# Layer norms of a recurrent and attention network: the inverse deviation on GpSimd as a power, instead of logarithm and exponential on ScalarE

### What is the reference?

```python
def _layernorm(x, axis=-1, eps=1e-05):          # the first norm, and the one ahead of the second half
    m = jnp.mean(x, axis=axis, keepdims=True)
    v = jnp.var(x, axis=axis, keepdims=True)
    return (x - m) / jnp.sqrt(v + eps)

def _ln(x, w, b):                               # twice in the recurrent part; the first one norms a normed tensor
    mu = jnp.mean(x, axis=-1, keepdims=True)
    var = jnp.mean((x - mu) ** 2, axis=-1, keepdims=True)
    return (x - mu) * lax.rsqrt(var + LN_EPS) * w + b

def _layer(x, ...):                             # twice for each batch
    ...
    x = x + o @ wo
    h = shift_token(x)
    mu = h.mean(-1, keepdims=True)
    var = h.var(-1, keepdims=True)
    h = (h - mu) / jnp.sqrt(var + 1e-05) * lg + lb
    h = h @ w1 + b1
    a, g = jnp.split(h, 2, axis=-1)
    h = a * jax.nn.gelu(g, approximate=False)
    x = x + h @ w2 + b2
```

### Which lines change?

The three functions on ScalarE that make inverse deviations are taken out, with their table loads. GpSimd makes them, as an add of eps and a `pow` with -0.5, both on 128x8 values, in the slots of the front part that ScalarE had used, and in each layer at the norm's place. The first norm's second deviation, for the norm of a normed tensor, was the exponential of a difference of two logarithms; it is now a product of two powers and the variance, with two multiplications on DVE.

```diff
--- before.py
+++ after.py
@@ -146,6 +146,8 @@
         log_b = sb("log_b", [P, NT])
         rstd = sb("rstd", [P, 2, NT])
         rstd2 = sb("rstd2", [P, NT])
+        minus_half = sb("minus_half", [P, NT])
+        eps_each = sb("eps_each", [P, NT])
 
         xn = sb("xn", [P, T])
         xn1 = sb("xn1", [P, T])
@@ -231,8 +233,8 @@
         mlp_loaded = sig("mlp_loaded", 32)
         out_sent = sig("out_sent", 16, raised=1)
 
-        ln0_stats, ln0_mv, ln0_logs, ln0_logd, ln0_rstd = (
-            sig("ln0_stats"), sig("ln0_mv"), sig("ln0_logs", 2), sig("ln0_logd"), sig("ln0_rstd", 2))
+        ln0_stats, ln0_mv, ln0_logs, ln0_rstd, ln0_again = (
+            sig("ln0_stats"), sig("ln0_mv"), sig("ln0_logs"), sig("ln0_rstd"), sig("ln0_again", 2))
         xn_t, hn_t = sig("xn_t"), sig("hn_t")
         xn_ps, hn_ps = sig("xn_ps"), sig("hn_ps")
         xn_c, h_c = sig("xn_c"), sig("h_c")
@@ -699,29 +701,8 @@
 
             act.wait_ge(ready0.sem, 1)
 
-            def rsqrt_of(k, turn, have, log, out):
-
-                tables(ACT.Ln)
-                act.wait_ge(have.sem, have.at(turn, 1))
-                fn(log_a[:, k, :], mv[:, k, :, 1], ACT.Ln, bias=cst("eps")).then_inc(log.sem, 1)
-                act.wait_ge(log.sem, log.at(turn, 1))
-                fn(rstd[:, k, :], log_a[:, k, :], ACT.Exp, scale=-0.5).then_inc(out.sem, 1)
-
             def block0(b):
-                yield
-                tables(ACT.Ln)
-                act.wait_ge(ln0_mv.sem, ln0_mv.at(b, 1))
-                fn(log_a[:, 0, :], mv[:, 0, :, 1], ACT.Ln, bias=cst("eps")).then_inc(ln0_logs.sem, 1)
-
-
-                fn(log_b[:, :], mv[:, 0, :, 1], ACT.Ln, bias=cst("eps_sq"), scale=1.0 + EPS).then_inc(ln0_logs.sem, 1)
-                act.wait_ge(ln0_logs.sem, ln0_logs.at(b, 1))
-                fn(rstd[:, 0, :], log_a[:, 0, :], ACT.Exp, scale=-0.5).then_inc(ln0_rstd.sem, 1)
-                yield
-                yield
-                act.wait_ge(ln0_logd.sem, ln0_logd.at(b, 1))
-                fn(rstd2[:, :], log_b[:, :], ACT.Exp, scale=0.5).then_inc(ln0_rstd.sem, 1)
-                for _ in range(4):
+                for _ in range(7):
                     yield
                 act.wait_ge(hn_ps.sem, hn_ps.at(b, 1))
                 fn(halves(h_pad[:, 1:T + 1]), both(6), ACT.Identity, bias=v("ln1_b"), scale=v("ln1_w")).then_inc(h_c.sem, 1)
@@ -793,7 +774,6 @@
                     yield
                 yield
                 yield
-                rsqrt_of(0, b, ln2_mv, ln2_log, ln2_rstd)
                 yield
                 yield
                 yield
@@ -815,7 +795,6 @@
                 for _ in range(7):
                     yield
 
-                rsqrt_of(0, b, ln3_mv, ln3_log, ln3_rstd)
                 for _ in range(3):
                     yield
                 act.wait_ge(y_ps.sem, y_ps.at(b, 1))
@@ -926,7 +905,6 @@
 
                 act.wait_ge(y_mid.sem, y_mid.at(li, 1))
                 fn(h_s[64:P, 1:T], y[64:P, 0:T - 1], ACT.Copy).then_inc(shifted2.sem, 1)
-                rsqrt_of(1, li, lnl_mv, lnl_log, lnl_rstd)
                 next(aside, None)
                 act.wait_ge(mlp_loaded.sem, mlp_loaded.at(li, 32))
                 for c in range(2):
@@ -973,6 +951,8 @@
             for n, s in enumerate((out_sent, out_done, wo_ps, y_done)):
                 nc.vector.memset(seed[:, n:n + 1], 0.0).then_inc(s.sem, 1)
             nc.vector.memset(v_att[:, :, D:D + 1], 1.0)
+            nc.vector.memset(minus_half[:, :], -0.5)
+            nc.vector.memset(eps_each[:, :], EPS)
             nc.vector.memset(p_win[:, :, :, 0:2 * P - KEYS], 0.0).then_inc(setup.sem, 1)
             dve.wait_ge(w_in.sem, 16 * 19)
             nc.vector.tensor_copy(mask[:, :], work[:, 0:P + 2 * KEYS])
@@ -1018,15 +998,16 @@
                 moments(0, b, lambda i: x_in[:, i, :], ln0_stats, ln0_mv)
                 yield
                 yield
-                dve.wait_ge(ln0_logs.sem, ln0_logs.at(b, 2))
-                tt(log_b[:, :], log_a[:, 0, :], log_b[:, :], ALU.subtract).then_inc(ln0_logd.sem, 1)
-                yield
-                yield
                 dve.wait_ge(ln0_rstd.sem, ln0_rstd.at(b, 1))
+                tt(log_b[:, :], log_a[:, 0, :], rstd[:, 0, :], ALU.mult).then_inc(ln0_again.sem, 1)
+                dve.wait_ge(ln0_again.sem, ln0_again.at(b, 1))
+                tt(rstd2[:, :], rstd2[:, :], log_b[:, :], ALU.mult).then_inc(ln0_again.sem, 1)
+                yield
+                yield
                 normalise(0, xn_tt, lambda i: x_in[:, i, :]).then_inc(xn_t.sem, 1)
                 nc.vector.tensor_copy(h_pad[:, 0:1], v("ts")).then_inc(hpad0.sem, 1)
                 yield
-                dve.wait_ge(ln0_rstd.sem, ln0_rstd.at(b, 2))
+                dve.wait_ge(ln0_again.sem, ln0_again.at(b, 2))
                 dve.wait_ge(xn_t.sem, xn_t.at(b, 1))
                 for i in range(NT):
                     last = ts_(hn_tt[:, i, :], xn_tt[:, i, :], rstd2[:, i:i + 1], None, ALU.mult)
@@ -1339,14 +1320,36 @@
         def _(pool):
             add = nc.gpsimd.tensor_tensor
 
+            pool.wait_ge(ready0.sem, 1)
+
+            def inverse_deviation(k, turn, have, added, done):
+
+                pool.wait_ge(have.sem, have.at(turn, 1))
+                add(log_a[:, k, :], mv[:, k, :, 1], eps_each[:, :], ALU.add).then_inc(added.sem, 1)
+                pool.wait_ge(added.sem, added.at(turn, 1))
+                add(rstd[:, k, :], log_a[:, k, :], minus_half[:, :], ALU.pow).then_inc(done.sem, 1)
+
             def block0(b):
-                for _ in range(71):
+                yield
+                pool.wait_ge(ln0_mv.sem, ln0_mv.at(b, 1))
+                add(log_a[:, 0, :], mv[:, 0, :, 1], eps_each[:, :], ALU.add)
+                nc.gpsimd.tensor_scalar(log_b[:, :], mv[:, 0, :, 1], 1.0 + EPS, EPS * EPS, ALU.mult, ALU.add).then_inc(ln0_logs.sem, 1)
+                pool.wait_ge(ln0_logs.sem, ln0_logs.at(b, 1))
+                add(rstd[:, 0, :], log_a[:, 0, :], minus_half[:, :], ALU.pow)
+                add(rstd2[:, :], log_b[:, :], minus_half[:, :], ALU.pow).then_inc(ln0_rstd.sem, 1)
+                for _ in range(62):
+                    yield
+                inverse_deviation(0, b, ln2_mv, ln2_log, ln2_rstd)
+                for _ in range(8):
                     yield
                 for j in range(4):
                     pool.wait_ge(kc_relu.sem, kc_relu.at(b, j + 1))
                     add(relus[j][:, 0:T], relus[j][:, 0:T], relus[j][:, 0:T], ALU.mult).then_inc(kc_sq.sem, 1)
                     yield
                     yield
+                for _ in range(7):
+                    yield
+                inverse_deviation(0, b, ln3_mv, ln3_log, ln3_rstd)
 
             def layer_part(li, aside):
                 for i in range(JOBS):
@@ -1366,7 +1369,9 @@
                             ALU.mult).then_inc(p_norm.sem, 1)
                     if n % 8 in STEP_SLOTS:
                         next(aside, None)
-                for _ in range(TAIL_SLOTS):
+                next(aside, None)
+                inverse_deviation(1, li, lnl_mv, lnl_log, lnl_rstd)
+                for _ in range(TAIL_SLOTS - 1):
                     next(aside, None)
 
             def batch(b, aside):
```

More of the change, by code:

```diff
@@ L1020, in block0 @@
                 yield
-                dve.wait_ge(ln0_logs.sem, ln0_logs.at(b, 2))
-                tt(log_b[:, :], log_a[:, 0, :], log_b[:, :], ALU.subtract).then_inc(ln0_logd.sem, 1)
+                dve.wait_ge(ln0_rstd.sem, ln0_rstd.at(b, 1))
+                tt(log_b[:, :], log_a[:, 0, :], rstd[:, 0, :], ALU.mult).then_inc(ln0_again.sem, 1)
+                dve.wait_ge(ln0_again.sem, ln0_again.at(b, 1))
+                tt(rstd2[:, :], rstd2[:, :], log_b[:, :], ALU.mult).then_inc(ln0_again.sem, 1)
                 yield
                 yield
-                dve.wait_ge(ln0_rstd.sem, ln0_rstd.at(b, 1))
                 normalise(0, xn_tt, lambda i: x_in[:, i, :]).then_inc(xn_t.sem, 1)
```

### What did one profiled run look like?

How to read it: one execution, slowest core, us unless ns; L and a number is a source line. 1 busy time by engine, 2 the same in 40 slices (tenths; PEclk the granted TensorE clock), 3 DMA queues, 4 the chain that set the end, 5 groups by cost and what they waited for, 6 DMA issues and landing times.

```text
span 3752.7 us, 48261 instructions
## 1 busy us (share of the span) xinstructions
PE 3152.2 (84%) x15856; PEld 1704.8 (45%) x15856; DVE 2072.1 (55%) x4981; ACT 1854.4 (49%) x3937; POOL 854.7 (23%) x804
## 2 busy tenths in 40 slices
PE   3588897988878899788988889888897988979897
PEld 1254453544535445444444444444454544535444
DVE  3346465565546565475654746546465565554554
ACT  2237454464535555355543655437454374543443
POOL 0013130231302223032230313213131131302231
PEclk7798998989989999889999899998998989989999
DMA  1000000100000000100001000010000100000000
GB/s 50 0 29 1 23 1 1 35 1 23 1 32 4 3 21 1 35 1 18 7 1 35 1 20 4 1 35 1 23 1 1 35 1 23 1 1 29 18 7 6
DMA packets 25402, 49.95 MB, mean 13 GB/s; under 512 B 3888, under 2 KB 20656, under 8 KB 22832
## 3 DMA queue, kind: packets, MB, share of 16 engines
q1 hardware_dynamic: 25136, 46.58, 3.7%
HBM read 42.38 MB, written 4.19 MB: 12 GB/s over the span
## 4 chain that ended last, share of the span: by engine, by line
PE 63%; DVE 15%; ACT 14%; issue 5%; POOL 2%; SPq 0%; ACTq 0%; DVEq 0%; DMA 0%; POOLq 0%
PE ps L552 10%; PE ps L342 7%; PE ps L502 6%; PE ps L598 5%; PE ps L611 5%; PE ps L654 4%; PE ps L583 4%; ACT p_win L698 3%; PE ps L627 3%; DVE top_s L1255 3%; PE ps L558 3%; PE ps L547 2%; PE ps L514 2%; PE ps L348 2%; PE ps L660 2%
## 5 line engine op out<-in xcount | busy, mean ns | idle before, releaser
L698 ACT ACTIVATE p_win<-ps,neg_top,rn_q 128x192 f32<-128x192 f32 x1024 | 514.1, 508 | 530.3 <-DVE neg_top L1259 530.0
L1365 POOL TENSOR_TENSOR p_win<-p_win,rden 128x384 f32<-128x384 f32 x512 | 437.1, 854 | 936.6 <-DVE rden L1272 936.6
L1355 POOL TENSOR_TENSOR big<-work 128x512 f32<-128x512 f32 x128 | 163.0, 1274 | 1676.2 <-DVE work L1243 1675.9
L552 PE MATMUL ps<-h_s,layer_w 128*128 128x512 f32 x1024 | 488.4, 601 | 4.0 <-ACT h_s L698 4.0
L1255 DVE TENSOR_REDUCE top_s<-ps 128x2 f32<-128x384 f32 x512 | 284.3, 555 | 320.9 <-PE ps L583 316.7
L598 PE MATMUL ps<-const,p_win 128*128 128x128 f32 x1920 | 329.8, 293 | 137.2 <-ACT work L698 95.9
L1243 DVE SCALAR_TENSOR_TENSOR work<-ps,lvec,rotary_table 128x512 f32<-128x512 f32 x512 | 359.7, 741 | 19.7 <-PE ps L552 5.9
L611 PE MATMUL ps<-work,v_win 128*64 128x128 f32 x3840 | 332.8, 290 | 20.4 <-DVE ff L1277 20.4
L598 PEld LDWEIGHTS ps<-const,p_win 128*128 128x128 f32 x1920 | 208.4, 145 | 270.5 <-POOL p_win L1365 196.7
L583 PE MATMUL ps<-big 64*128 64x192 f32 x2048 | 329.2, 401 | 0.0
L552 PEld LDWEIGHTS ps<-h_s,layer_w 128*128 128x128 f32 x1024 | 185.7, 190 | 202.6 <-issue 195.9
(11 more groups left out here) (210 smaller groups left out, 4750.9 us busy)
## 6 DMA issues: line engine op xcount, KB each, us to landing
layer_w<-in_layers SPq DMA_DIRECT2D x16, 1536.0 KB, 7.1
mlp_w<-in_mlps SPq DMA_DIRECT2D x16, 533.0 KB, 5.6
x_in<-in_x SPq DMA_DIRECT2D x8, 512.0 KB, 4.6
out<-work SPq DMA_DIRECT2D x8, 512.0 KB, 3.8
rotary_table<-in_table SPq DMA_DIRECT2D x1, 2048.0 KB, 10.0
front_w<-in_front SPq DMA_DIRECT2D x1, 1408.0 KB, 5.7
work<-in_mask SPq DMA_DIRECT2D x1, 256.0 KB, 4.6
lvec<-in_lvecs SPq DMA_DIRECT2D x16, 6.5 KB, 6.0
```

Of the source, the lines that this page charges most:

```text
L552: mm(ps[:, kind, :], wqk[:, kind, hp, :], cols, start=True, stop=True).then_inc(qk4_ps.sem, 1)
L698: return nc.scalar.activation(out, in_, func, **more)
L1365: add(p, p, rden[:, (n - 1) % 4, :].rearrange("p (e u) -> p e u", u=1).broadcast_to((P, 2, KEYS)), ALU.mult).then_inc(p_norm.sem, 1)
```

### What were the times without the change?

| | |
|---|---|
| time, median of 3 (lowest, highest) | 3753.73 us (3753.34, 3761.25) |
| the profiled execution's own time | 3754.52 us |
| its span | 3752.7 us |
| TensorE busy | 3152.2 us, 84% |
| VectorE (DVE) busy | 2072.1 us, 55% |
| ScalarE (ACT) busy | 1854.4 us, 49% |
| GpSimd (POOL) busy | 854.7 us, 23% |
| chain that ended last, by engine | PE 63%, DVE 15%, ACT 14%, issue 5%, POOL 2% |
| ScalarE's table loads | 150 at L698 (192.4 us), 83 at L693 (106.5 us) |

### What did the forecast say?

TensorE was taken to wait at the layer norms' chains. 9 us lost (nine exposed norms 7, first batch's front part 2) less 8 gained from table loads made about 1 us over 3753.7: 3755 us, between 3742 and 3782.

### What happened to the run time?

New time over old: 1.0041, so close to no change.

The changed kernel takes 3773.72 us (median of 6 runs, 3768.24 to 3777.52) against 3758.91 us (6 runs) for the kernel before on the same chips. The ratio is 1.0041, with a 95% interval of 1.0029 to 1.0054: slower by 0.4%, some 15 us. The profiled execution has a span of 3772.1 us against 3752.7 us; the profile before belongs to one of the shortest executions of that kernel, so the 19.4 us between the two spans are more than the medians differ by.

The account below looks back on a forecast made before the run.

Parts of the forecast that it names:

- The hop of a layer's norm: Last DVE aggregate to first normalisation in a layer: 1.4 us with add and power on GpSimd, 0.8 us more than before.
- From the hop to the time: Norms inside the layers: nine stay exposed and lose 7 us; in seven second layers another norm's normalisation hides the longer hop.
- the prediction's own case for a power of 3 us: If the power takes 3 us, twelve exposed hops and part of the hidden seven cost over 35 us, 3782 us net.
- The tables: Seven first layers: without Ln both loads go; the Gelu reload before v_c's Gelu, 1.28 us each, gains 8 us.
- The front part of the first batch: The three norms of the first batch's front part add about 2 us.
- The front parts inside the loop: No cost counted here: waits that block the engine's order move from ScalarE to GpSimd, which is mostly idle.
- The prediction's strongest case on the other side: Power as short as the add: exposed hops grow hardly 0.2 us, 2 us lost, ScalarE relief brings more: 3745 us.

### Why was the prediction right in its range and wrong in its sum?

The prediction gave 3755 us, some 1 us more than before, within 3742 to 3782. Measured were 3773.72 against 3758.91 us, ratio 1.0041 (1.0029 to 1.0054). The time lies in the range, which was 40 us wide; the difference was forecast at 1 us where 15 were measured, and the terms of the sum were wrong in both directions. That the range holds is luck as far as the sum goes: what made the kernel slower, the norms of the front parts, stood in it with 2 us.

**The main cause.** It is the power on GpSimd, some 1.65 us for 128x8 values, in the norms of the front part, above all in the first norm, where two of them stand one behind the other in front of DVE. With every power replaced by a multiplication of 0.20 us, all else as changed, the kernel took 0.9993 of the time before (0.9983 to 1.0002). With the powers in the front parts alone it took 1.0045 (1.0028 to 1.0062), the whole loss; with the first norm's alone 1.0035 (1.002 to 1.0049); with those in the layers alone 0.9984 (0.9974 to 0.9994), less than before. No run had the front parts' norms on GpSimd without the power and the layers' norms on ScalarE, so how much of the loss is the move itself and not the power is not measured apart.

**The hop of a layer's norm: 1.4 us estimated, 2.05 us measured.** The prediction put the whole path from the last aggregate to the first normalisation at 1.4 us against 0.61 before. The add was as short as it thought (0.20 us), the power longer. It named rightly which hops are exposed: nine grew by 1.44 us, and seven, where another norm stands in DVE's order, by 0.16 us.

**From the hop to the time: 7 us lost forecast, nothing measured.** This step failed. In the kernel with GpSimd in the layers alone the stretches of projection and norm grew by 12.2 us, but its time was 0.16% less than before: 8.5 us came back in the MLPs behind the norms. TensorE falls to the clock of 1.2 GHz (granted 0.50) while it waits for the norm, and runs its transposes and first MLP matmuls at that. When the wait is 1.4 us longer, more of that time passes while it has nothing to do. In the last batch, where no table load went away between norm and MLP, the wait, the transposes and the first seven MLP matmuls stood like this before (first fence) and after (second), with the granted clock behind the busy times:

```profile
3716.00:3721.80 5.80, 1.09 (x8) 0.86 (x8) 3.65 (x22) 0.82 (x3) 0.00 (x0) 0.91 0.00 0
3721.80:3724.00 2.20, 1.96 (x8) 1.44 (x9) 1.30 (x5) 0.78 (x1) 0.00 (x0) 0.50 0.00 0
3724.00:3727.70 3.70, 3.70 (x7) 1.63 (x6) 0.00 (x0) 2.06 (x2) 0.00 (x0) 0.52 0.02 4
```

```profile
3734.00:3741.60 7.60, 1.09 (x8) 0.85 (x8) 3.96 (x23) 0.61 (x1) 1.85 (x2) 0.79 0.00 0
3741.60:3743.80 2.20, 2.01 (x8) 1.50 (x9) 1.25 (x4) 0.78 (x1) 0.00 (x0) 0.50 0.00 0
3743.80:3746.40 2.60, 2.60 (x7) 1.29 (x6) 0.00 (x0) 2.06 (x2) 0.00 (x0) 0.73 0.02 6
```

The same seven matmuls take 1.1 us less, out of a wait 1.44 us longer. That is not all of it. The second layers' MLPs of the changed kernel were 0.3 to 0.9 us shorter in seven batches where the hop grew by only 0.16 us, and the kernel with GpSimd in the layers alone was also 7.2 us shorter in jobs and steps and 2.1 us in the similarities; why just there is not shown. The Trainium skill, page "TensorE: Matmul & The Clock Gate", section "What's actually happening", says that the clock's changes aren't tied to the program's own start, so that the number of matmuls at half clock differs from run to run; the trace agrees in that jobs and steps of the first layers, the same program each time, ran at a granted clock of 0.91 in one batch and 0.93 in the next. It is no free gain: with a second power in each of the 16 norms the hops grew by a further 1.5 to 1.6 us each, 25 us in all, and the trace was 27.6 us longer than that of the changed kernel (36 us by the ratios of the medians), as the second layers' MLPs lost again what they had gained. That kernel, with 3.3 us of powers in each of the 16 norms, was 1.37% or 51 us over the one before; the prediction's own case for a power of 3 us, 28 us more than before, was priced too low.

**The tables: 8 us gained forecast, under 2 us measured.** The prediction saw rightly that two loads vanish in each of seven first layers (14 of the 25 by which 233 loads became 208) and held the reload of the Gelu table, 1.28 us, for exposed. With the loads put back and nothing else, the seven MLP stretches grew by 1.63 us in all. TensorE was at four matmuls of the MLP when ScalarE loaded. In four batches of the kernel before it came to the waiting result 0.36 to 0.55 us after it was there, and in three, at a higher clock, it stood 0.55 us for it; with the loads put back into the changed kernel it stood 0.3 us in five of seven. So the reload was exposed for 0 to 0.55 us and not for 1.28. That a queue has an operation that needs a result doesn't say how long it waits for it; the row of TensorE beside it would have said so. The Trainium skill, page "ScalarE: Activation LUTs", section "Table sets: the hidden batching unit", puts a load at about 2.7 us and advises to batch by set; here each of them took 1.28 us, with 1.31 us from the end of the operation before it (1322.48) to the start of the one behind it (1323.79), and the measurement decides.

**The front part of the first batch: 2 us forecast, 9.3 us in the trace.** This step failed too. The prediction counted three norms with one hop each. The first norm makes two powers in a row and DVE's order puts its two multiplications, which need both, ahead of the normalisation: 4.26 us against 0.67. The early table load of ScalarE, which the removed function had made, is now made late, after a wait: 1.28 us. The two other norms grew by 1.42 us each. That is 7.7 us of waits. What they come to at the end of this part goes with the clock. Here are the kernel before, the changed one, and two with the same front part: with the table loads put back in the layers, and with the layers' norms on ScalarE again.

```profile
0.00:194.32 194.32, 83.81 (x211) 34.63 (x211) 73.40 (x160) 55.09 (x62) 7.78 (x8) 0.75 0.08 25
```

```profile
0.00:203.59 203.59, 86.25 (x211) 35.89 (x211) 73.62 (x163) 48.05 (x50) 15.08 (x16) 0.73 0.08 25
```

```profile
0.00:199.46 199.46, 82.17 (x211) 34.28 (x211) 73.64 (x163) 48.01 (x50) 15.07 (x16) 0.75 0.08 25
```

```profile
0.00:205.57 205.57, 88.09 (x211) 36.46 (x211) 73.62 (x163) 48.04 (x50) 15.10 (x16) 0.70 0.07 24
```

The same program took 5.1 us more than before at a granted 0.75, 9.3 at 0.73 and 11.3 at 0.70. With the first norm alone on GpSimd, an early delay of about 5 us had shrunk to 2.6 us at the end of the part, at 0.75.

**The front parts inside the loop: not in the sum, some 11 us in the trace.** The prediction let the waits move to an idle engine and counted nothing for it. But DVE waits in its own order too. In the middle part it stood 2.56 us for the second power between two copies that TensorE needs, 0.3 us of TensorE's time in each of seven batches, 2.1 us, and nothing in the kernel without powers:

```profile
1148.64 0.17 DVE L1002 TENSOR_TENSOR log_b<-log_a,rstd 128x8 f32<-128x8 f32 x1 [2.56 <-POOL rstd L1339]
```

Then jobs and steps of the first layers took 9.3 us more. In that stage DVE waits 0.35 us longer at one and the same place in each of seven batches, 2.5 us, in every kernel with the first norm on GpSimd, with power or without, and in neither of those with it on ScalarE; the matmul that the trace names as the reason had the same times. The rest goes with the low clock: TensorE's busy time in these stretches rose from 939.41 to 949.30 us for the same matmuls. This term is no fixed price either: with the same front parts and a second power in the layers, the same stretches were only 3.2 us longer than before. The kernel without powers has the same wait of DVE, and its jobs and steps are 6.8 us longer than before, but its other stretches are shorter and its time is not longer.

**What stays open.** Why DVE waits at that place isn't shown; the program of DVE changed by two instructions ahead of it, and no run tried that alone. Nor can the clock's share be divided further: the same stretch ran at different clocks in kernels that differ only elsewhere. The whole is known better than its parts (layers alone -0.16%, front parts alone +0.45%, both +0.41%; within their intervals the first two may well add up to the third). The prediction's strongest case on the other side, 3745 us if the power took as little as an add, had the direction but not the size: that is 0.23% less than before, and without powers the kernel took 0.07% less, with an interval of 0.17% less to 0.02% more.

### What carries over to other kernels?

An operation that moves off a busy engine must be priced on the new one before anything else: eight columns of a power on GpSimd cost 1.65 us where add or multiply cost 0.20 us and ScalarE's pair of logarithm and exponential took a hop of 0.61 us. Look for every place where a chain needs more than one result of it, and for the engine that waits in its own order: the norms of the front parts cost 0.45%, and the 16 in the layers, whose waits stand in plain sight, cost nothing. A table load counts only for as long as the row of the consuming engine shows that it stood idle for it, here 0 to 0.55 us of 1.28. And a difference of some us in one stretch of one trace is not the price of an edit while the clock changes: the same front part came out 5.1 to 11.3 us longer than before.

### What was not expected of the hardware?

- The longer wait that made nothing slower: nine hops 1.44 us longer each, and a kernel at 0.9984 of the time, in part since TensorE did more of its low-clock time waiting and more of its matmuls at the full clock (seven matmuls in 2.60 us at a granted 0.73, against 3.70 us at 0.52).
- The power takes some 1.65 us for 128x8 values, eight times the add of the same size (0.20 us).
- ScalarE needed a table load ahead of an operation that only scales and adds, when nothing had been loaded yet: 1.28 us at 29.88 us in the changed kernel, where before the load for the logarithm stood in an early wait.
